# One program for all stages: window attention, two dynamic convolutions and window attention without meeting points, with the last block's paddings set by GpSimd

## What was changed

The three blocks become one: banks are allocated once, and the stages are ordered by semaphores alone. The convolution's first matmuls wait for the first block's last `place_y`. The convolution's large tiles are borrowed from the last block's `x_all`, so that the last block's padded tiles exist while the convolutions run, and GpSimd sets their paddings after its last DMA issue. In the second layer the upper halves of both images are convolved and added first; the last round's up and additions are moved into the last block's steps (`finish_up` at TensorE's step -3, `finish_adds` at VectorE's step -2). GpSimd's first cut waits for the upper halves only, and both halos are filled at its step 0 (one was filled behind the convolutions before). An up waits for each bank by itself, and so does each addition. TensorE's warming matmuls of step -3 are left out in the last block.

The diff, without changes of indentation alone, cut:

```diff
+class Stage:
+    def wait_for(self, eng):
+        eng.wait_ge(self.done, self.count)
+class SwinBuffers:
+    def __init__(self, nc, ctx, name, shape, from_image):
+        self.x_wide = sb("x_all", [P, shape.windows, C])
...
+    def pad_ones(self, eng):
+        for pad in (self.xn1_t, self.xn2_t, self.att_t):
+            last = eng.memset(pad[...], 1.0)
+        last.then_inc(self.pads_done, 1)
+    def pad_zeros(self, eng):
+        for pads in ((self.q_t, self.k_t), (*self.prob, *self.v_pair)):
+            for pad in pads:
+                last = eng.memset(pad[...], 0.0)
+            last.then_inc(self.pads_done, 1)
+    def pad_sums(self, eng):
+        eng.wait_ge(self.pads_done, 3)
+        for pair in self.v_pair:
+            eng.memset(pair[0:SLOT, :, :, :, HEAD_DIM:HEAD_DIM + 1], 1.0)
+            last = eng.memset(pair[SLOT:P, :, :, :, 2 * HEAD_DIM + 1:2 * HEAD_DIM + 2], 1.0)
+        last.then_inc(self.pads_done, 1)
...
 # swin_block, TensorE's step(k)
-            if k < 0:
+            if k < 0 and (k > -3 or not from_image):
                 keep_warm(2, banks[1])
+            if k == -1:
+                before.wait_for_all(pe)
...
             if ahead and from_image:
                 take_x(k + 3)
+            if k == -3:
+                before.finish_up(pe)
 # swin_block, GpSimd's step(k)
             if ahead and from_image:
+                if k == -3:
+                    pool.wait_ge(pads_done, 4)
+                    before.wait_for_top(pool)
                 if k == 1:
-                    pool.wait_ge(halo_done, 2)
+                    pool.wait_ge(halo_done, 2 * IMAGES)
                 cut_x(k + 3)
...
             if k == 0 and from_image:
-                fill_halo(pool, image, IMAGES - 1, halo_done)
+                before.wait_for_all(pool)
+                for i in range(IMAGES):
+                    fill_halo(pool, image, i, halo_done)
 # swin_block, VectorE
             if further and (k + 2 > 0 or from_image):
                 ln1_stats(k + 2)
+            if k == -2:
+                before.finish_adds(dve)
...
-        for pad in (xn1_t, xn2_t, att_t):
-            last = dve.memset(pad[...], 1.0)
...
+        if not from_image:
+            buffers.pad_ones(dve)
+            ln1_stats(0)
+            buffers.pad_zeros(dve)
+            buffers.pad_sums(dve)
+            weights.fold1(dve, banks[0])
+        else:
+            dve.wait_ge(pads_done, 4)
         swin_steps(shape, step)
+    return Stage(y_placed if to_image else None, QUADS)
 # dyn_conv_pair
+    wh_t = borrow(TURNS, OUTPUTS).rearrange("p (i o) -> p i o", o=OUTPUTS)
...
+    def order(n):
+        if n == LAYERS - 1:
+            return [(b, g) for g in range(HALVES) for b in range(IMAGES)]
+        return [(b, g) for b in range(IMAGES) for g in range(HALVES)]
+    def use_of(n, b, g):
+        return IMAGES * HALVES * n + order(n).index((b, g))
+    def up(pe, n, b, g):
+        use = use_of(n, b, g)
+        pe.wait_ge(mid_done, use + 1)
+        for c in range(GROUP):
+            if use > 0:
+                pe.wait_ge(up_added, GROUP * (use - 1) + c + 1)
+            pe.matmul(unit_ps[c][0:C, 0:UNIT], w_up[group(c), n, :], mid[group(c), b, g, :],
+                      start=True, stop=True).then_inc(up_done, 1)
+    def add_up(dve, n, b, g):
+        use = use_of(n, b, g)
+        for c in range(GROUP):
+            dve.wait_ge(up_done, GROUP * use + c + 1)
+            first = UNIT_ROWS * (GROUP * g + c)
+            rows = image[0:C, b, first:first + UNIT_ROWS, 0:SIDE]
+            dve.scalar_tensor_tensor(rows, unit_ps[c][0:C, 0:UNIT].rearrange("c (r x) -> c r x", r=UNIT_ROWS),
+                                     b_up[:, n:n + 1], rows, ALU.add, ALU.add).then_inc(up_added, 1)
-            if use > 0:
-                pe.wait_ge(up_added, GROUP * use)
...
+            first, second, third, fourth = order(n)
+            convolve(n, *first)
+            convolve(n, *second)
+            up(pe, n, *first)
+            convolve(n, *third)
+            up(pe, n, *second)
+            convolve(n, *fourth)
+            up(pe, n, *third)
             if n + 1 < LAYERS:
                 features(n + 1, 0, 0)
                 features(n + 1, 0, 1)
-            up(n, 1, 1)
-            if n + 1 < LAYERS:
+                up(pe, n, *fourth)
                 features(n + 1, 1, 0)
                 features(n + 1, 1, 1)
                 logits(n + 1)
+        before.wait_for(pe)
...
 # dyn_conv_pair, GpSimd, after its shift_rows
-        pool.wait_ge(up_added, ADDS * (LAYERS - 1) + UNITS)
-        fill_halo(pool, image, 0, halo_done)
+        last_buffers.pad_ones(pool)
+        last_buffers.pad_zeros(pool)
+        last_buffers.pad_sums(pool)
 # ConvTail: what the last block calls
+    def finish_up(self, pe):
+        self.up(pe, LAYERS - 1, *self.final)
+    def finish_adds(self, dve):
+        self.add_up(dve, LAYERS - 1, *self.final)
+    def wait_for_top(self, pool):
+        pool.wait_ge(self.up_added, ADDS * (LAYERS - 1) + IMAGES * GROUP)
+    def wait_for_all(self, eng):
+        eng.wait_ge(self.up_added, ADDS * LAYERS)
```

More of the change, by code:

```diff
@@ L1 @@
 from contextlib import ExitStack
+import math
 import numpy as np
@@ L238, in swin_block @@
+def swin_block(nc, block, banks, name, weights, buffers, consts, x_in, image, y_out, later, before):
     shape = weights.shape
@@ new lines, in swin_block, with _, load_x @@
+    h_done, gelu_done = sem("h_done"), sem("gelu_done")
+    b2_added, mlp_done, y_done = sem("b2_added"), sem("mlp_done"), sem("y_done")
+    if to_image:
+        y_taken, y_placed = sem("y_taken"), sem("y_placed")
+    y_stored = [sem(f"y_stored{i}") for i in range(2)] if not to_image else None
+    @block.sync
+    def _(sp):
+        def load_x(n):
+            windows = slice(TILES * LOADS[n][0], min(TILES * LOADS[n][1], shape.windows))
+            sp.dma_start(x_all[:, windows, :], x_in[:, windows, :]).then_inc(x_loaded[n], DMA)
+        if not from_image:
+            load_x(0)
+            weights.load_qkv(sp, weights.qkv_parts[0::2])
+            weights.load(sp, weights.parts[0::2])
+            load_x(1)
+            weights.load_rel(sp)
+            for n in range(2, len(LOADS)):
+                load_x(n)
+        later.load(sp)
+        if not to_image:
+            for j in range(QUADS):
+                n = shape.tiles(j)
+                sp.wait_ge(y_done, j + 1)
+                sp.dma_start(y_out[:, TILES * j:TILES * j + n, :], y[j % 2][:, 0:n, :]
+                             ).then_inc(y_stored[j % 2], DMA)
+            for i in range(2):
+                sp.wait_ge(y_stored[i], DMA * len(range(i, QUADS, 2)))
@@ new lines, in _, with copy, xn1_t_copy, key_copy @@
+    @block.scalar
+    def _(act):
+        def copy(dst, src, scale=1.0):
+            return act.activation(dst, src, ACT.Copy, scale=scale)
+        def xn1_t_copy(j):
+            n = shape.tiles(j)
+            act.wait_ge(xn1_t_done, j + 1)
+            if j < 1:
+                act.wait_ge(pads_done, 1)
+            copy(xn1_t[0:C, 0:n, :, 0:N], by_token(xn1_bank, n)[0:C]).then_inc(xn1_t_copied, 1)
+        def key_copy(j):
+            n = shape.tiles(j)
+            act.wait_ge(k_done, j + 1)
+            if j == 0:
+                act.wait_ge(pads_done, 2)
+            if j == 0 and not from_image:
+                act.wait_ge(weights.loaded, DMA * len(weights.parts))
+            for e in range(2):
+                last = act.activation(k_t[0:C, e, 0:n], by_token(k_bank, n)[0:C], ACT.Copy,
+                                      scale=head_mask[:, e:e + 1])
+            last.then_inc(k_copied, 1)
+        def query_copy(j):
+            n = shape.tiles(j)
+            act.wait_ge(q_done, j + 1)
+            copy(q_t[:, 0:n, :, 0:N], by_token(q_bank, n)[0:C], HEAD_DIM ** -0.5).then_inc(q_copied, 1)
+        def exp(j, s):
+            probs = prob[s][:, 0:shape.tiles(j), :, 0:N]
+            act.wait_ge(sub_done, SLOTS * j + s + 1)
+            act.activation(probs, probs, ACT.Exp).then_inc(exp_done, 1)
+        def prob_t_copy(j, s):
+            n = shape.tiles(j)
+            act.wait_ge(pt_done, SLOTS * j + s + 1)
+            copy(prob_t[s][:, 0:n, :, 0:N], by_slot(pt_bank[s], n)[:, :, :, 0:N]).then_inc(pt_copied, 1)
+        def att_t_copy(j):
+            n = shape.tiles(j)
+            act.wait_ge(att_t_done, j + 1)
+            copy(att_t[0:C, 0:n], by_slot(att_bank, n)[0:C, :, :, 0:N]).then_inc(att_t_copied, 1)
+        def xn2_t_copy(j):
+            n = shape.tiles(j)
+            act.wait_ge(xn2_t_done, j + 1)
+            copy(xn2_t[0:C, 0:n], by_token(xn2_bank, n)[0:C]).then_inc(xn2_t_copied, 1)
+        def gelu(j, i):
+            n = shape.tiles(j)
+            act.wait_ge(h_done, 3 * j + i + 1)
+            act.activation(hid_t[:, i, 0:n], by_token(h_bank[i], n), ACT.Gelu).then_inc(gelu_done, 1)
+        def step(k):
+            prev, here, after, further = (0 <= k + n < QUADS for n in (-1, 0, 1, 2))
```

(255 more changed lines are left out.)

1456 lines of the change are left out of this document (568 added, 888 removed).

## The program it belongs to

```python
# x: (16, 56, 56, 96).  Four layers in a row:
# L0: window attention block (Swin), window 8, shift 4, 6 heads, MLP 96 -> 384 -> 96
# L1, L2: residual dynamic convolution (below);  L3: as L0 with window 7, shift 3
def swin(x):
    xw = window_partition(roll(layer_norm(x), -shift))
    q, k, v = split(xw @ qkv_w + qkv_b)
    a = softmax(q * scale @ k.T + relative_bias + shift_mask)
    x = x + roll(window_merge((a @ v) @ proj_w + proj_b), shift)
    return x + gelu(layer_norm(x) @ w1 + b1) @ w2 + b2

def dyn_conv(x):
    pf = relu(x @ W1.T + b1) @ W2.T + b2              # 32 features of a pixel
    mask = softmax(pf @ mask_token.T, axis=pixels)    # 8 masks
    mwf = (mask.sum(0)[..., None] * pf).sum(axis=(1, 2))
    conv_w = (mwf @ Wh.T + bh).reshape(B, 32, 32, 3, 3)   # filters of each image
    xp = quick_gelu(x @ Wd.T + bd)
    xd2 = quick_gelu(conv3x3(xp, conv_w))
    return xd2 @ Wu.T + bu + x
```

## Baseline

| | |
|---|---|
| device time, median of 3 runs | 518.97 us (515.67 to 552.3) |
| profiled execution, its own time | 514.66 us |
| span of its slowest core | 512.6 us (cores: 507.3 to 512.6) |
| TensorE / VectorE / ScalarE / GpSimd busy | 91% / 73% / 61% / 57% |
| mean granted TensorE clock, die 0 / die 1 | 0.958 / 0.963 of full speed |
| first block; convolutions; last block | to 209.35 us; 210.00 to 282.86 us; from 283.15 us |

### Profiler output for the unedited kernel

One profiled execution on the slowest core, in us unless ns is written; L12 is line 12 of the kernel. 1 busy time (PEld: TensorE's weight loads), 2 busy tenths in 40 slices (PEclk: granted clock), 3 DMA queues, 4 the chain that ended last, 5 costly groups with the idle time before them and its releaser, 6 DMA issues. The chain is left out here.

```text
span 512.6 us, 15860 instructions; the slowest of 8 cores (507.3 to 512.6 us)
## 1 busy us (share of the span) xinstructions
PE 463.9 (91%) x6463; PEld 325.3 (63%) x6463; DVE 376.4 (73%) x1391; ACT 311.7 (61%) x534; POOL 294.2 (57%) x429
## 2 busy tenths in 40 slices
PE   6789999999979998879886479899999999999995
PEld 4456776777746775352441247688778778777783
DVE  7897888888768874234326749688888888898762
ACT  1557887777757774452521036577777777778871
POOL 5677688666636431170810368677777777776331
PEclk9998999999989999999979579799999999999998
DMA  6418300000000000060520000000000000000000
GB/s 132 124 14 194 56 3 1 3 1 3 3 2 2 3 2 1 19 173 9 133 65 1 0 2 2 3 13 16 13 14 14 14 14 23 17 15 14 14 13 24
DMA packets 15323, 14.94 MB, mean 29 GB/s; under 512 B 10160, under 2 KB 14036, under 8 KB 14932
## 3 DMA queue, kind: packets, MB, share of 16 engines
q1 hardware_dynamic: 11884, 11.08, 8.8%
q0 software_dynamic: 1536, 2.50, 2.0%
q10 hardware_dynamic: 1832, 0.37, 0.4%
HBM read 6.38 MB, written 2.41 MB: 17 GB/s over the span
## 5 line engine op out<-in xcount | busy, mean ns | idle before, releaser
L692 POOL TENSOR_TENSOR first_prob<-first_prob,first_row_max 128x512 f32<-128x512 f32 (+1 forms) x39 | 38.5, 994 | 36.0 <-DVE first_row_max L821 35.7
L685 POOL TENSOR_TENSOR last_rstd<-last_moments,minus_half 98x4 f32<-98x4 f32 x32 | 32.7, 1021 | 46.0 <-DVE last_moments L776 46.0
L692 POOL TENSOR_TENSOR last_prob<-last_prob,last_row_max 128x392 f32<-128x392 f32 x48 | 40.8, 851 | 20.4 <-DVE last_row_max L821 20.4
L714 POOL TENSOR_SCALAR last_xn<-last_x_all,last_moments,last_rstd 98x96 f32<-98x96 f32 x64 | 44.5, 706 | 1.7
L685 POOL TENSOR_TENSOR first_rstd<-first_moments,minus_half 128x4 f32<-128x4 f32 (+1 forms) x26 | 25.7, 988 | 34.6 <-DVE first_moments L776 34.6
L512 PE MATMUL last_bank<-last_xn_t,last_w 128*128 128x392 f32 x96 | 44.0, 549 | 1.2 <-ACT last_xn_t L596 1.2
L1425 POOL DMA_DIRECT2D conv_down<-conv_front x48 | 23.8, 504 | 31.6 <-ACT conv_front L1377 31.6
L596 ACT ACTIVATE last_xn_t<-last_bank 96x392 f32<-96x392 f32 x32 | 15.8, 494 | 42.4 <-PE last_bank L374 42.4
L512 PE MATMUL first_bank<-first_xn_t,first_w 128*128 128x512 f32 (+1 forms) x78 | 39.8, 603 | 1.3 <-ACT first_xn_t L596 1.3
L522 PE MATMUL last_bank<-last_w,last_hid_t 128*98 128x96 f32 x384 | 36.9, 253 | 0.0
L596 ACT ACTIVATE last_prob_t<-last_bank 128x392 f32<-128x392 f32 x48 | 23.1, 505 | 21.1 <-PE last_bank L459 21.1
(11 more groups left out here) (222 smaller groups left out, 1223.2 us busy)
## 6 DMA issues: line engine op xcount, KB each, us to landing
conv_down<-conv_front SPq DMA_DIRECT2D x48, 50.8 KB, 2.5
conv_down<-conv_front POOLq DMA_DIRECT2D x48, 50.8 KB, 2.3
conv_w_hyper<-L_Wh SPq DMA_DIRECT2D x2, 1188.0 KB, 10.5
y<-last_y SPq DMA_DIRECT2D x16, 147.0 KB
first_x_all<-x SPq DMA_DIRECT2D x1, 1392.0 KB, 6.6
first_x_all<-x SPq DMA_DIRECT2D x1, 768.0 KB, 6.4
first_w<-L_w ACTq DMA_DIRECT2D x2, 144.0 KB
last_w<-L_w SPq DMA_DIRECT2D x2, 144.0 KB
```

Source lines behind the costliest of these rows:

```text
L685: pool.tensor_tensor(rstd[:, 0:n], moments[:, 5, 0:n], minus_half[0:TOKENS, 0:n], ALU.pow).then_inc(rstd_done, 1)
L692: pool.tensor_tensor(logits, logits, row_max[:, s, 0:2 * n].unsqueeze(2).to_broadcast([P, 2 * n, N]), ALU.subtract).then_inc(sub_done, 1)
L714: last = pool.tensor_scalar(xn1[:, t, :], tokens_of(j)[:, t, :], moments1[:, 3, t:t + 1], rstd1[:, t:t + 1], ALU.subtract, ALU.mult)
```

## On the chip

The edit saved 2.7% of the run time.

The kernel after takes 503.91 us (median of 4 runs, 503.15 to 505.5) against 519.04 us before; the ratio of the two is 0.9734, with a 95% interval of 0.9679 to 0.9788. It is faster by 2.7%. The profiled execution took 503.15 us, its slowest core 501.0 us; the eight cores lie between 494.8 and 501.0 us, where they lay between 507.3 and 512.6 us.

The account below looks back on a forecast made before the run. Latency, not throughput, was taken to bound the kernel between the last convolution and the last block's steady state. Terms 11 + 1 + 0.3 - 0.7, about 12 us, off about 517 gave 505 us, 499 to 511 in 8 of 10.

Parts of the forecast that it names:

- The paddings leave VectorE's chain, and the start comes 11 us sooner: Last block's start: GpSimd sets paddings early, in about 6 us; transposes come at about 285 instead of 296.10 us.
- VectorE copies once its third half is added, and the last halves are added while GpSimd normalises: Last block's start: first copy near 279 us, the last halves' 2.2 us of additions beside 3.8 us of normalisation.
- The first meeting point returns 0.3 us: Between the first block and the convolutions: dropping the meeting point was to save 0.3 us.
- An addition that waits for one up matmul instead of four gives perhaps 1 us in the first layer: First convolution layer: additions no longer wait 1.12 us for all four up matmuls, perhaps 1 us saved.
- Both halos at one step lose 0.7 us: Last block: both halos filled at the same step, a loss of 0.7 us.
- TensorE's clock: Last block's start: the clock was expected still to fall there, so no gain was counted for it.
- The way to a slower kernel: Convolutions' tail holds up the last block through in-order queues: 12 us lost, half clock costs 10 more, 527 us.

## Afterwards

### Why the prediction was right

The forecast was 505 us, and 503.91 us came. The main cause: the last block's start, from the second layer's filters to its first VectorE copy, lasts 13.37 us where it lasted 24.44 us (cores whose convolutions run at full clock). These 11.07 us are nearly the whole gain that can be read from the traces at equal clock, 11.3 us. Neither the paddings nor the rest of the change gives it alone: the paddings moved alone bring 3.70 us, everything but the paddings 4.30 us, both together 11.07 us.

- *The paddings leave VectorE's chain, and the start comes 11 us sooner.* Right in mechanism and sum. VectorE spent 6.61 us on memsets before its first copy; with the paddings put back on VectorE the copy came 6.77 us later and the kernel took 510.96 us (the kernel before took 516.03 us in that series). GpSimd set them in 6.0 us (261.49 to 267.48 on core 0; about 6 us was forecast) and then stood idle for 9.32 us.
- *What the forecast didn't say* is that the paddings alone would have brought only about half their length. With them gone and the three blocks as before, VectorE waited 3.11 us for the meeting, the cut, the warming matmuls and the transposes, and the kernel took 514.35 us in the same series. All but the meeting's 0.46 us had run under the memsets, where they cost nothing. The whole (11.07 us) exceeds the sum of its two parts (3.70 + 4.30 us) by 3.07 us. Some 2.65 us of that are this hidden wait, which is won only when both the memsets and the wait behind them are taken away; the rest is that with the paddings alone the convolutions' rounds ran 0.25 us longer than before, and that the memsets cost 6.77 us in one kernel and 6.61 us in the other.
- *VectorE copies once its third half is added, and the last halves are added while GpSimd normalises.* Right, and each part of the arrangement is needed. With the last up and additions put back in front of the last block's start, it was 2.13 us longer. With the image's halves in the old order it was 1.82 to 2.16 us longer, since the cut then runs behind the third round instead of beside it. With three blocks and meeting points it was 2.03 to 2.38 us longer, most of it the same lost overlap. The higher figures are of cores whose first transposes ran at half clock. From the copy to the transposes of the normalised quad nothing changed (6.15 and 6.14 us).
- *The first meeting point returns 0.3 us.* The stretch across it fell from 8.87 to 8.53 us, and with three blocks it was 8.87 us again.
- *An addition that waits for one up matmul instead of four gives perhaps 1 us in the first layer.* Mis-sized: that stretch fell by 0.58 us. With up and additions again waiting for whole rounds it was 0.81 us longer, and the last block's start 0.78 us longer, so that the same waits are also a part of the 11.07 us. The first layer's round was 3.35 us before and is 2.96 to 3.19 us after.
- *Both halos at one step lose 0.7 us.* Right. GpSimd now makes four copies before the fifth quad's cut, where it made two. From the transposes of the third normalised quad to those of the fourth it is 8.67 to 8.71 us on all cores before and 9.35 to 9.37 us on all cores after, about 0.66 us more. It is 9.35 to 9.38 us too with the paddings alone, in three blocks and in the old order, where both halos still lie at one step, and with the paddings back on VectorE. No run put the halos back by themselves.

GpSimd's timeline on core 0 of the kernel after, the halos and the cut behind them:

```profile
303.13 0.35 POOL L231 COPY image<-image 96x168 f32<-96x168 f32 x1
303.54 0.33 POOL L233 COPY image<-image 96x177 f32<-96x177 f32 x1
303.82 0.35 POOL L231 COPY image<-image 96x168 f32<-96x168 f32 x1
304.24 0.33 POOL L233 COPY image<-image 96x177 f32<-96x177 f32 x1
304.63 0.90 POOL L743 COPY last_x_t<-image 96x98 f32<-96x98 f32 x4
```

Measured at full clock the terms are 11.07 + 0.58 + 0.34 - 0.7 = 11.3 us; 11.6 us were forecast and taken as 12. The cores' spans fell by a little more, 12.5 us in the median (510.15 to 497.65 us) and 11.8 us in the mean. For TensorE's clock nothing had been counted; the mean granted clocks of the dies are 0.958 and 0.963 before and 0.969 and 0.981 after. With one profiled execution of each kernel, no run shows that this is the change's doing. How close 505 us came is in part luck: the kernel before, taken as 517 us, measured 519.04 us beside the result and 516.03 us in the series of the experiments. The way to a slower kernel, a tail that holds up the last block's first steps, didn't come about: TensorE put the fourth up between the first and the second quad's transposes (278.39 to 280.79), ahead of anything that had to wait for it.

### What to carry to other kernels

A serial stretch ahead of a pipeline's first tile hides whatever runs beside it. Before counting the length of what is taken off one engine, read what else would end that engine's wait: here 6.6 us of memsets alone were worth 3.7 us, and the cut, the transposes and the convolutions' last additions had to be moved too to get 11. Meeting points between stages cost little to cross (about 0.2 to 0.35 us here); what they cost is the overlap they forbid (about 2 us here), and that is had only if the order of the work lets the next stage's first tile be ready early. For changes of 2 us against runs that scatter by as much, stretches between two instructions of every core (here equal to 0.1 us where the clock is equal) tell more than the times.

### What was not expected of the hardware

GpSimd's memsets are as fast as VectorE's: three of 128x512 in 1.48 us against 1.56 us, two of 128x816 in 1.52 us against 1.60 us, one of 96x784 in 0.77 us against 0.71 us; only the small ones (64x24) are slower, 0.14 us against 0.08 us. VectorE's pooling instruction beside the first of them (at 261.53) took 0.56 us, as those before it did. The Trainium skill (GPSIMD Engine Reference, Engine selection) puts GpSimd at about half of VectorE's speed for operations of two inputs and near the line rate for those of one; a memset has no input, and by these rows it belongs with the latter.

The granted clock differs between cores that run the same program at the same place. Two cores of the kernel after, 300 to 320 us: busy time of PE, PEld, DVE, ACT and POOL in the stretch, granted clock, DMA share, GB/s; first core 1,

```profile
300.00:310.00 10.00, 7.46 (x119) 5.53 (x106) 9.58 (x38) 4.94 (x11) 8.54 (x17) 1.00 0.02 4
310.00:320.00 10.00, 9.57 (x108) 6.75 (x109) 7.66 (x29) 7.07 (x12) 6.65 (x12) 0.83 0.00 0
```

then core 5:

```profile
300.00:310.00 10.00, 7.35 (x130) 5.59 (x132) 9.55 (x37) 5.19 (x12) 8.56 (x16) 1.00 0.01 2
310.00:320.00 10.00, 10.00 (x118) 7.77 (x103) 9.23 (x38) 8.01 (x15) 7.79 (x13) 1.00 0.01 2
```

Both had TensorE busy for about 7.4 of the 10 us before; core 1 then spent part of the next 10 us at 1.2 instead of 2.4 GHz, and core 5 none. From the second quad's transposes to the end core 1 took 208.68 us and core 5 204.03 us. The eight cores of that execution lie between 203.98 and 208.68 us there, and those of the kernel before between 203.25 and 208.05 us; with the waits for whole rounds all eight lay within 0.3 us. So a scatter of up to 5 us within one execution, larger than most single terms of the change, comes and goes.
